# x2 normalised by ScalarE in place, and the row loops written out, in a gated linear attention and FFN kernel

## The chip, the cores and the metric

The kernel runs on one core of a Trainium2 chip. The metric is the device time of one execution in microseconds (us). Engines are named as in the profile: PE (TensorE matmuls), PEld (its weight loads), DVE (VectorE), ACT (ScalarE), POOL (GpSimd) and SP (SyncE, which issues most transfers).

## What is computed

The input is `x` of shape (4, 512, 128): four batch rows of 512 tokens. Each row goes through a gated linear attention block, a layer norm, a five-matrix feed-forward block (FFN) and another layer norm. Cut to what matters:

```python
state = state * gate[..., None] + vt[..., None] * kt[..., None, :]     # scan over 512 tokens
out_t = einsum('bhvk,bhk->bhv', state, qt)
...
out = (out - mu) / sqrt(var + 1e-05) * gamma + beta
attn = (out * silu(x @ Wg)) @ Wout
x2 = layernorm(x + attn)
h = silu(tlin(x2, w1_w, w1_s)) * tlin(x2, w2_w, w2_s)
h = gelu(tlin(h, h1_w, h1_s))
h = gelu(tlin(h, h2_w, h2_s))
out = layernorm(x2 + tlin(h, w3_w, w3_s))
```

## The kernel before

The program is written by hand for each engine: every engine has its own list of instructions, and semaphores join them. An engine takes its list strictly in order, so a waiting instruction holds all that stand behind it. Matrix products are split into a rounded part (`_hi`) and a rest (`_lo`), so ACT rounds a tensor, DVE or POOL makes the rest, and PE multiplies both.

The four batch rows overlap: in step `a` (a = 1, 2, 3) PE, ACT, DVE and POOL finish the attention of row `a` and, between its pieces, run the FFN of row `f = a - 1`. Ahead of the steps stands a prologue that projects all rows and runs the attention of row 0 alone; behind them stands the FFN of row 3. The names and lines that matter here, in the order of one step:

- The attention's end: DVE adds the last partial sums (`last_sums`, L1123), PE centers and transposes them (L601, L595), DVE applies the gate (`apply_gate`, L1165) and takes token statistics, POOL makes `o_rstd` (L390, a power), PE projects (L616), and DVE adds the residual from `x_tok` into the PSUM bank `A[0]` and takes the statistics of x1 (`add_x`, L1175 to L1179). POOL makes `r_rstd` (L390).
- x2: DVE normalises `A[0]` tile by tile into a buffer `x2` (`x2_normalise`, L1140, four instructions). PE transposes it (`transpose_x2`, L622), ACT rounds the transpose (`round_x2`, L913), DVE makes the rest (`rest_of_x2`, L1191). Later ACT copies `x2` into `x_tok`, the residual's buffer (`keep_x2`, L906), from where DVE adds it to the FFN's output (`add_x2`, L1216).
- The FFN of row f meanwhile: PE's second hidden layer (`ffn_hidden` L673, `ffn_hidden_rest` L683; blocks 0 to 3), for each block two gelus on ACT (`ffn_gelu`, L938 for the rounded one, L941 for the full one), a rest on DVE (`rest`, L1210), then the last matrix (`ffn_out_hi` L692, which needs all four L938; `ffn_out_rest` L699, which needs all four rests). `transpose_x2` stands between these two on PE. In the text "gelu(2,3)" is the gelu pair of layer 2, block 3.
- Then ACT loads the table of silu (L988), scales the FFN's output (`scale_y`, L946), and the first layer of row a's FFN runs (`ffn_in` L649/L654, silu L922, product L1198, rounding L928), while DVE begins the scan of row a + 1 (`scan` L1104, `read_out` L1115) on operands that PE transposed (`transpose_u`, L588).

In the prologue's end a flag decides between two copies of the PE program, one with and one without the weights' rests: PE counts (`count_lo`, L734), DVE turns the count into a flag (`flag_lo`, L1232), PE loads the flag into a register (L852) and branches. All of PE's work of the steps stands behind that branch; it begins with `transpose_x2(0)`.

Steps 1 and 2 are a hardware loop of two passes on each of PE, ACT, DVE and POOL (`Fori`); step 3 is written out behind it. SP stores rows 0 to 2 in a loop of three passes. Inside a loop a wait's number depends on the loop register.

## Time and profile before

| what | us |
|---|---|
| runs shown, median of 3 | 197.07 (195.88 to 199.62) |
| the profiled execution, its own time | 196.7 |
| its span, first to last instruction | 194.9 |
| around the span (196.7 - 194.9) | 1.8 |

The times inside the program are microseconds from the span's start. A row of a timeline gives start, duration, engine, line, operation, operands, count, and in brackets how long the engine had been idle and what ended that. PEclk is the granted clock of TensorE as a share of full speed (1.00 is 2.4 GHz, 0.50 is 1.2 GHz).

### The profile page before, as it was taken

The numbers are of one execution on the slowest core, as the hardware profiler recorded it, in microseconds if no ns is written. First come the engines' busy times: TensorE is split into PE (matmuls) and PEld (weight loads), VectorE is DVE, ScalarE is ACT, GpSimd is POOL, SyncE is SP. The second block draws the span as 40 slices with busy tenths as digits, with TensorE's granted clock in tenths as the row PEclk, the third lists the DMA queues.
The fourth block names the chain that finished last, engine by engine and source line by source line (L and its number), as shares of the span: only waits on it lengthen the run. The fifth ranks groups of instructions, "written<-read, shape, count | busy, mean of one in ns | idle before, by whom it ended". The sixth has DMA issues, their size and how long they took to land.

```text
span 194.9 us, 2750 instructions
## 1 busy us (share of the span) xinstructions
PE 162.5 (83%) x790; PEld 124.5 (64%) x790; DVE 147.9 (76%) x301; ACT 117.1 (60%) x188; POOL 113.2 (58%) x94
## 2 busy tenths in 40 slices
PE   1859988889079999899999879999996998799940
PEld 1637766669067786687778668578774876476730
DVE  1398986977637999898999997989999785703351
ACT  4534467996015745178774546667553779888723
POOL 8979699929501869585187859609684221661012
PEclk9999999999757999999999999999999999999995
DMA  4999700000000000000000001000000100001101
GB/s 121 323 408 414 260 3 0 0 2 2 3 3 0 3 2 0 0 0 5 0 0 0 0 0 54 0 0 0 0 0 3 54 2 0 0 0 29 30 0 54
DMA packets 6191, 8.65 MB, mean 44 GB/s; under 512 B 513, under 2 KB 5026, under 8 KB 5666
## 3 DMA queue, kind: packets, MB, share of 16 engines
q1 hardware_dynamic: 5602, 5.60, 9.0%
q0 software_dynamic: 576, 2.88, 3.8%
q8 instruction: 7, 0.11, 0.2%
q14 instruction: 6, 0.05, 0.1%
HBM read 7.43 MB, written 1.05 MB: 44 GB/s over the span
## 4 chain that ended last, share of the span: by engine, by line
PE 29%; DVE 15%; issue 5%; ACT 5%; POOL 4%; DVEq 1%; POOLq 0%; ACTq 0%
PE ffn L683 9%; PE ffn L673 9%; DVE state L1104 3%; PE att L588 2%; DVE y L1115 2%; DVE y L1120 2%; DVE f_lo L1210 1%; PE ffn L649 1%; DVE o_acc L1123 1%; PE att L601 1%; POOL u_tok L369 1%; PE ffn L654 1%; ACT f_hi L938 1%; ACT full L922 1%; PE att L572 1%
## 5 line engine op out<-in xcount | busy, mean ns | idle before, releaser
L413 POOL TENSOR_TENSOR f_lo<-full,f_hi 128x512 fp32r<-128x512 f32 x20 | 26.0, 1312 | 34.6 <-ACT f_hi L928 18.6
L1104 DVE TENSOR_TENSOR_SCAN state<-gate,att 128x512 f32<-128x512 f32 x32 | 38.3, 1209 | 3.0 <-PE att L588 3.0
L938 ACT ACTIVATE f_hi<-ffn,vec_cols 128x512 fp32r<-128x512 f32 x32 | 22.0, 689 | 27.5 <-PE ffn L683 27.4
L673 PE MATMUL ffn<-f_hi,h_hi 128*128 128x512 f32 x128 | 36.6, 404 | 1.7 <-ACT f_hi L928 1.3
L683 PE MATMUL ffn<-f_lo,h_hi 128*128 128x512 f32 x128 | 35.6, 399 | 0.0
L673 PEld LDWEIGHTS ffn<-f_hi,h_hi 128*128 128x128 f32 x128 | 23.5, 188 | 8.7 <-ACT f_hi L928 2.9
L1210 DVE TENSOR_TENSOR f_lo<-ffn,f_hi 128x512 fp32r<-128x512 f32 x28 | 18.9, 685 | 12.4 <-ACT ffn L941 11.4
L683 PEld LDWEIGHTS ffn<-f_lo,h_hi 128*128 128x128 f32 x128 | 23.9, 188 | 5.8 <-DVE f_lo L1210 0.4
L369 POOL TENSOR_TENSOR u_tok<-kv_tok 128x1024 f32<-128x1024 f32 (+1 forms) x12 | 27.3, 2281 | 0.4 <-issue 0.4
L385 POOL TENSOR_TENSOR o_acc<-o_acc,y 128x512 f32<-128x512 f32 x16 | 20.7, 1291 | 7.4 <-DVE y L1115 7.2
L1115 DVE TENSOR_TENSOR y<-att,state 128x512 f32<-128x512 f32 x32 | 21.1, 669 | 0.0
L588 PE MATMUL att<-ident,u_tok 128*128 128x128 f32 x128 | 19.4, 287 | 0.0
L588 PEld LDWEIGHTS att<-ident,u_tok 128*128 128x128 f32 x128 | 16.4, 149 | 3.4 <-DVE state L1104 1.2
L941 ACT ACTIVATE ffn<-ffn,vec_cols 128x512 f32<-128x512 f32 x24 | 15.9, 662 | 0.8
L572 PE MATMUL att<-q_hi,rep 128*128 128x512 f32 (+1 forms) x32 | 14.7, 460 | 0.7 <-DVE y L1115 0.7
L922 ACT ACTIVATE full<-ffn,vec_cols 128x512 f32<-128x512 f32 x16 | 11.0, 688 | 6.5 <-PE ffn L654 5.1
L649 PE MATMUL ffn<-x_hi,w_hi 128*128 128x512 f32 x32 | 14.1, 442 | 0.8 <-DVE full L1198 0.5
L654 PE MATMUL ffn<-x_lo,w_hi 128*128 128x512 f32 x32 | 13.4, 418 | 0.2 <-DVE x_lo L1191 0.2
L573 PE MATMUL att<-q_lo,rep 128*128 128x512 f32 (+1 forms) x32 | 12.9, 403 | 0.0
L1198 DVE SCALAR_TENSOR_TENSOR full<-ffn,vec_cols,full 128x512 f32<-128x512 f32 x12 | 8.8, 747 | 3.7 <-ACT full L922 3.3
L390 POOL TENSOR_TENSOR o_rstd<-o_var,half_neg 128x4 f32<-128x4 f32 x4 | 5.0, 1249 | 8.3 <-DVE o_var L1136 8.2
L421 POOL TENSOR_TENSOR h_lo<-h_raw,h_hi 128x1024 fp32r<-128x1024 f32 x4 | 9.5, 2380 | 0.1
(162 smaller groups left out, 310.3 us busy)
## 6 DMA issues: line engine op xcount, KB each, us to landing
h_raw<-in_hT SPq DMA_DIRECT2D x2, 1024.0 KB, 12.7
h_hi<-in_hT POOLq DMA_DIRECT2D x2, 1024.0 KB, 12.1
x_tok<-in_x SPq DMA_DIRECT2D x4, 256.0 KB, 5.9
out<-out_tok SPq DMA_DIRECT2D x3, 256.0 KB, 2.3
w_raw<-in_w12T SPq DMA_DIRECT2D x1, 512.0 KB, 5.5
w_hi<-in_w12T POOLq DMA_DIRECT2D x1, 512.0 KB, 9.1
xT_raw<-in_xT SPq DMA_DIRECT2D x1, 256.0 KB, 2.7
proj_raw<-in_proj SPq DMA_DIRECT2D x2, 128.0 KB, 2.4
```

The lines of the kernel that those rows point to most:

```text
L369: nc.gpsimd.tensor_tensor(u_tok[:, j].rearrange("p k (h v) -> p k h v", v=DH), v_b.unsqueeze(1).to_broadcast([P, DH, HEADS, DH]), k_b.unsq ...
L385: nc.gpsimd.tensor_tensor(o_acc[:], first, y[:, k % 4], ALU.add).then_inc(summed, 1)
L413: nc.gpsimd.tensor_tensor(lo[:, o], full_block(layer, o), hi[:, o].bitcast(F32), ALU.subtract).then_inc(pool_rested, 1)
L572: nc.tensor.matmul(q_bank(b, k)[:], rep[:, k], q_hi[:, b], start=True, stop=False)
L588: last = nc.tensor.transpose(A[2 + k % 2][:, tile(j)], u_tok[:, j, k], ident[:])
L649: nc.tensor.matmul(bank[:], w12_hi[:, n, tile(o)], x2_hi[:], start=True, stop=False)
L673: nc.tensor.matmul(bank[:], h_hi[:, layer - 1, c, tile(o)], src_hi[:, c], start=(c == 0), stop=False)
L683: last = nc.tensor.matmul(out_bank(layer, o)[:], h_hi[:, layer - 1, c, tile(o)], hidden[layer - 1][1][:, c], start=False, stop=(c == OB - 1))
L938: nc.scalar.activation(hidden[layer][0][:, o], bank[:], ACT.Gelu, scale=scales[:, 1 + layer, o:o + 1]).then_inc(gelu_hi_ready, 1)
L1104: nc.vector.tensor_tensor_scan(state[:, k % 3], gate[:, b], A[2 + k % 2][:], 0.0, ALU.mult, ALU.add).then_inc(scanned, 1)
L1115: nc.vector.tensor_tensor(y[:, k % 4], q_bank(b, k)[:], state[:, k % 3], ALU.mult).then_inc(y_ready, 1)
L1210: nc.vector.tensor_tensor(lo[:, o], full_block(layer, o), hi[:, o].bitcast(F32), ALU.subtract).then_inc(dve_rested, 1)
```

## The change

DVE's four normalising instructions and ACT's copy go. In their place ACT computes x2 as `scale * in + bias`, four instructions, from the PSUM bank straight into the residual's buffer `x_tok`; the scale is `r_rstd`, and the bias `r_shift = -mean * rstd` comes from one small new DVE instruction (`r_minus`) and one small new POOL instruction (`r_shift`). In the steps ACT does this between gelu(2,2) and gelu(2,3); in the prologue behind its last silu. PE's transposes read `x_tok`. All loops over rows are written out on SP, POOL, PE, ACT and DVE, with constants in their waits. Blank lines and comments also go, so line numbers differ. The core of the diff:

```diff
             def r_rstd_of(b):
                 rstd_of(b, r_var, r_var_ready, r_rstd, r_rstd_ready)
+                pool.wait_ge(r_rstd_ready, b + 1)
+                pool.wait_ge(r_minus_ready, b + 1)
+                if b >= 1:
+                    pool.wait_ge(x2_ready, TILES * b)
+                nc.gpsimd.tensor_tensor(r_shift[:], r_minus[:], r_rstd[:], ALU.mult).then_inc(r_shift_ready, 1)
...
-                    last = nc.tensor.transpose(A[1][:, tile(j)], x2[:, j], ident[:])
+                    last = nc.tensor.transpose(A[1][:, tile(j)], x_tok[:, b, j], ident[:])
...
-            def keep_x2(b):
-                act.wait_ge(x2_ready, TILES * (b + 1))
-                nc.scalar.copy(x_tok[:, b], x2[:]).then_inc(x2_kept, 1)
+            def x2_normalise(b):
+                act.wait_ge(r_rstd_ready, b + 1)
+                act.wait_ge(r_shift_ready, b + 1)
+                for j in range(TILES):
+                    nc.scalar.activation(x_tok[:, b, j], A[0][:, tile(j)], ACT.Identity, scale=r_rstd[:, j:j + 1],
+                                         bias=r_shift[:, j:j + 1]).then_inc(x2_ready, 1)
...
                 ffn_gelu(f, 2, 2)
+                x2_normalise(a)
                 ffn_gelu(f, 2, 3)
...
             silu_of_g(3)
+            x2_normalise(0)
             round_x2(0)
...
                 mean_and_variance(b, r_stats, r_stats_ready, r_mv, r_mv_ready, r_var, r_var_ready)
-            def x2_normalise(b):
-                dve.wait_ge(r_rstd_ready, b + 1)
-                if not (isinstance(b, int) and b == 0):
-                    dve.wait_ge(x2T_ready, b)
-                    dve.wait_ge(x2_kept, b)
-                normalise(x2, x2_ready, A[0], r_mv, r_rstd)
+                nc.vector.tensor_scalar(r_minus[:], r_mv[:, :, 0], -1.0, 1.0, ALU.mult,
+                                        ALU.mult).then_inc(r_minus_ready, 1)
...
                 rest(f, 2, 1)
-                x2_normalise(a)
                 rest(f, 2, 2)
...
-            x2_normalise(0)
             flag_lo()
...
-            with dve.Fori(0, B - 2) as i:
+            for i in range(B - 2):
...
-                with pe.Fori(0, B - 2) as i:
+                for i in range(B - 2):
...
-            with act.Fori(0, B - 2) as i:
+            for i in range(B - 2):
...
-            with pool.Fori(0, B - 2) as i:
+            for i in range(B - 2):
...
-            with sp.Fori(0, B - 1) as b:
+            for b in range(B - 1):
```

The order on ACT at the end of the second hidden layer, in the loop's body before (steps 1 and 2; `f_hi` and `ffn` are the gelus' outputs, `x_hi` the rounded x2; the brackets name the semaphores waited for):

```order
L938 ACTIVATE f_hi<-ffn,vec_cols 128x512 [waits hid_ready]
L941 ACTIVATE ffn<-ffn,vec_cols 128x512 [waits gelu_hi_ready]
L936 REGISTER_ALU
L938 ACTIVATE f_hi<-ffn,vec_cols 128x512 [waits hid_ready]
L941 ACTIVATE ffn<-ffn,vec_cols 128x512 [waits gelu_hi_ready]
L909 REGISTER_ALU
L912 ISA [waits x2T_ready]
L913 CAST x_hi<-att 128x512 [waits b_ready]
L988 ACT_TABLE_LOAD
```

The same place of step 1 on ACT now (line numbers of the changed kernel; L849 and L852 are the gelus, L821 the normalising):

```order
L849 ACTIVATE f_hi<-ffn,vec_cols 128x512 [waits hid_ready]
L852 ACTIVATE ffn<-ffn,vec_cols 128x512 [waits gelu_hi_ready]
L821 ACTIVATE x_tok<-att,r_shift,r_rstd 128x128 [waits r_shift_ready,r_rstd_ready]
L821 ACTIVATE x_tok<-att,r_shift,r_rstd 128x128 x3
L849 ACTIVATE f_hi<-ffn,vec_cols 128x512 [waits hid_ready]
L852 ACTIVATE ffn<-ffn,vec_cols 128x512 [waits gelu_hi_ready]
L828 CAST x_hi<-att 128x512 [waits b_ready,x2T_ready]
L894 ACT_TABLE_LOAD
```

Four ACTIVATEs and a wait for POOL's `r_shift` now stand ahead of the last gelu pair, and the register instructions are gone.

The order on DVE at the end of the prologue before (`r_var` is the variance of x1, `lo_flag` the flag for PE's branch):

```order
L1136 TENSOR_TENSOR r_var<-r_mv,eps 128x4 [waits r_mv_ready]
L1341 TENSOR_SCALAR lo_any<-lo_sums 128x6 [waits lo_summed]
L1140 TENSOR_SCALAR x<-att,r_mv,r_rstd 128x128 [waits r_rstd_ready]
L1140 TENSOR_SCALAR x<-att,r_mv,r_rstd 128x128 x3
L1232 TENSOR_SCALAR lo_flag<-att 1x1 [waits lo_count_ready]
L1155 TENSOR_TENSOR x_tok<-ffn,x_tok 128x512 [waits x_loaded1,beta_part_ready,lo_flag_ready]
```

The same place on DVE now:

```order
L1034 TENSOR_TENSOR r_var<-r_mv,eps 128x4 [waits r_mv_ready]
L1069 TENSOR_SCALAR r_minus<-r_mv 128x4
L1214 TENSOR_SCALAR lo_any<-lo_sums 128x6 [waits lo_summed]
L1111 TENSOR_SCALAR lo_flag<-att 1x1 [waits lo_count_ready]
L1047 TENSOR_TENSOR x_tok<-ffn,x_tok 128x512 [waits x_loaded1,beta_part_ready,lo_flag_ready]
```

The flag no longer stands behind the four normalising instructions and their wait for POOL's `r_rstd`; one small instruction more stands ahead of it.

## Rows read from the trace of the kernel before

**Rows 1.** Page, busy time of each engine and its share of the span.

```profile
PE 162.5 (83%) x790; PEld 124.5 (64%) x790; DVE 147.9 (76%) x301; ACT 117.1 (60%) x188; POOL 113.2 (58%) x94
```

**Rows 2.** Timeline of DVE, PE and ACT at the prologue's end.

```profile
49.25 1.36 DVE L1140 TENSOR_SCALAR x<-att,r_mv,r_rstd 128x128 f32<-128x128 f32 x4 [1.04 <-POOL r_rstd L390]
50.53 0.14 DVE L1232 TENSOR_SCALAR lo_flag<-att 1x1 int32<-1x1 f32 x1
...
48.60 0.44 PE L734 MATMUL att<-ones,lo_any 128*1 128x1 f32 x12
55.02 1.12 PE L622 MATMUL att<-ident,x 128*128 128x128 f32 x4 [5.98 <-issue]
...
56.18 0.59 ACT L913 CAST x_hi<-att 128x512 fp32r<-128x512 f32 x1 [9.38 <-PE att L622]
```

**Rows 3.** Timeline of ACT, end of layer 2 in steps 1, 2 and 3.

```profile
87.63 0.66 ACT L941 ACTIVATE ffn<-ffn,vec_cols 128x512 f32<-128x512 f32 x1
88.79 0.69 ACT L938 ACTIVATE f_hi<-ffn,vec_cols 128x512 fp32r<-128x512 f32 x1 [0.49 <-PE ffn L683]
...
123.13 0.69 ACT L938 ACTIVATE f_hi<-ffn,vec_cols 128x512 fp32r<-128x512 f32 x1 [0.49 <-PE ffn L683]
...
157.37 0.66 ACT L941 ACTIVATE ffn<-ffn,vec_cols 128x512 f32<-128x512 f32 x1
158.52 0.69 ACT L938 ACTIVATE f_hi<-ffn,vec_cols 128x512 fp32r<-128x512 f32 x1 [0.49 <-PE ffn L683]
```

**Rows 4.** Timeline of PE: the last matrix's rests in steps 1 and 2.

```profile
90.22 1.23 PE L699 MATMUL ffn<-f_lo,w_hi 128*128 128x512 f32 x4
...
125.21 1.61 PE L699 MATMUL ffn<-f_lo,w_hi 128*128 128x512 f32 x4
```

**Rows 5.** Timeline of ACT in row 3: four normalising instructions and the next gelu.

```profile
177.03 1.64 ACT L953 ACTIVATE out_tok<-out_tok,e_shift,e_rstd 128x128 f32<-128x128 f32 x4
178.57 0.67 ACT L938 ACTIVATE f_hi<-ffn,vec_cols 128x512 fp32r<-128x512 f32 x1
```

**Rows 6.** Timeline of POOL (steps 1, 2, 3) and ACT (step 2).

```profile
87.08 1.01 POOL L390 TENSOR_TENSOR r_rstd<-r_var,half_neg 128x4 f32<-128x4 f32 x1 [0.77 <-DVE r_var L1136]
...
114.84 0.20 POOL L403 TENSOR_TENSOR e_shift<-e_minus,e_rstd 128x4 f32<-128x4 f32 x1 [0.16 <-POOL e_rstd L390]
115.41 2.15 POOL L369 TENSOR_TENSOR u_tok<-kv_tok 128x1024 f32 x1 [0.37 <-issue]
...
122.65 1.01 POOL L390 TENSOR_TENSOR r_rstd<-r_var,half_neg 128x4 f32<-128x4 f32 x1 [0.94 <-DVE r_var L1136]
...
156.63 1.01 POOL L390 TENSOR_TENSOR r_rstd<-r_var,half_neg 128x4 f32<-128x4 f32 x1 [3.22 <-DVE r_var L1136]
...
115.23 1.65 ACT L953 ACTIVATE out_tok<-out_tok,e_shift,e_rstd  x4 [2.41 <-POOL e_shift L403]
```

**Rows 7.** Timeline of ACT and PE around the copy of step 1.

```profile
101.56 0.62 ACT L906 COPY x_tok<-x 128x512 f32 x1
102.23 0.69 ACT L938 ACTIVATE f_hi<-ffn,vec_cols 128x512 fp32r<-128x512 f32 x1
...
101.10 1.09 PE L683 MATMUL ffn<-f_lo,h_hi 128*128 128x512 f32 x4
```

**Rows 8.** Windows: busy us of each engine (count), then granted clock, DMA share, GB/s.

```profile
51.00:51.50 0.50, 0.00 (x0) 0.00 (x0) 0.50 (x2) 0.00 (x0) 0.30 (x1) 0.50 0.00 0
```

**Rows 9.** Timeline of PE: first-layer stage of rows 0 and 2, first and last.

```profile
55.93 1.91 PE L588 MATMUL att<-ident,u_tok 128*128 128x128 f32 x8
...
65.59 1.30 PE L673 MATMUL ffn<-f_hi,h_hi 128*128 128x512 f32 x4
...
126.66 1.04 PE L588 MATMUL att<-ident,u_tok 128*128 128x128 f32 x8
...
134.86 1.32 PE L673 MATMUL ffn<-f_hi,h_hi 128*128 128x512 f32 x4
```

**Rows 10.** Timeline of PE: idle ahead of the centering in the prologue.

```profile
39.91 0.66 PE L595 MATMUL att<-ident,o_acc 128*128 128x128 f32 x4 [1.81 <-DVE o_acc L1123]
```

More of the change, by code:

```diff
@@ L123, in gla_ffn_kernel @@
         r_rstd = sb("r_rstd", [P, TILES])
-        x2 = sb("x2", [P, TILES, HID])
+        r_minus = sb("r_minus", [P, TILES])
+        r_shift = sb("r_shift", [P, TILES])
         SLOTS = 3
@@ L215, in gla_ffn_kernel @@
         x2T_ready = sem("x2T_ready")
-        x2_kept = sem("x2_kept")
+        r_minus_ready = sem("r_minus_ready")
+        r_shift_ready = sem("r_shift_ready")
         x2_hi_ready = sem("x2_hi_ready")
@@ L285, in q_bank @@
         def q_bank(b, k):
-            first_row = isinstance(b, int) and b == 0
+            first_row = b == 0
             return A[k % 2 if first_row else 1 - k % 2]
@@ L377, in sum_over_k @@
                     if k == 1:
-                        if not (isinstance(b, int) and b == 0):
+                        if b >= 1:
                             pool.wait_ge(oT_ready, b)
@@ L396, in r_rstd_of @@
                 rstd_of(b, r_var, r_var_ready, r_rstd, r_rstd_ready)
+                pool.wait_ge(r_rstd_ready, b + 1)
+                pool.wait_ge(r_minus_ready, b + 1)
+                if b >= 1:
+                    pool.wait_ge(x2_ready, TILES * b)
+                nc.gpsimd.tensor_tensor(r_shift[:], r_minus[:], r_rstd[:], ALU.mult).then_inc(r_shift_ready, 1)
             def e_rstd_of(b):
@@ L558, in replicate_q @@
                 if k == 0:
-                    if isinstance(b, int) and b == 0:
+                    if b == 0:
                         pe.wait_ge(q_lo_ready, 1)
@@ L563, in replicate_q @@
                 elif k == 1:
-                    if isinstance(b, int) and b == 0:
+                    if b == 0:
                         pe.wait_ge(kv_copied, 1)
@@ L577, in transpose_u @@
                     pe.wait_ge(u_ready, TILES * (b + 1))
-                    if not (isinstance(b, int) and b == 0):
+                    if b >= 1:
                         pe.wait_ge(o_stats_ready, TILES * b)
                 elif k == 1:
-                    if isinstance(b, int) and b == 0:
+                    if b == 0:
                         pe.wait_ge(z_log_ready, 1)
@@ L638, in ffn_in @@
                     pe.wait_ge(x2_hi_ready, b + 1)
-                    if isinstance(b, int) and b == 0:
+                    if b == 0:
                         pe.wait_ge(beta_part_added, B)
@@ L902, in fold_beta @@
                 nc.scalar.activation(wout_beta[:], wout[:], ACT.Identity, scale=beta_col).then_inc(wout_beta_ready, 1)
-            def keep_x2(b):
-                act.wait_ge(x2_ready, TILES * (b + 1))
-                nc.scalar.copy(x_tok[:, b], x2[:]).then_inc(x2_kept, 1)
+            def x2_normalise(b):
[4 more added lines that the diff above has]
+                                         bias=r_shift[:, j:j + 1]).then_inc(x2_ready, 1)
             def round_x2(b):
                 act.wait_ge(x2T_ready, b + 1)
-                if not (isinstance(b, int) and b == 0):
+                if b >= 1:
                     act.wait_ge(b_ready, OB * b)
@@ L974, in first_layer @@
                 nc.scalar.preload_act_table_set(GELU_SET)
-                keep_x2(b)
                 for o in range(OB):
@@ L1041, in _ @@
             nc.scalar.preload_act_table_set(GELU_SET)
-            keep_x2(0)
             for o in range(OB):
                 ffn_gelu(0, 1, o)
-            with act.Fori(0, B - 2) as i:
+            for i in range(B - 2):
                 step(i + 1, i, True)
@@ L1074, in outer_product @@
                 dve.wait_ge(kv_copied, 2 * b + j // 2 + 1)
-                if not (isinstance(b, int) and b == 0):
+                if b >= 1:
                     dve.wait_ge(uT_ready, DH * b)
@@ L1101, in scan @@
                     dve.wait_ge(y_ready, DH * b + k - 2)
-                elif not (isinstance(b, int) and b == 0):
+                elif b >= 1:
                     dve.wait_ge(y_ready, DH * b)
@@ L1111, in read_out @@
                     dve.wait_ge(summed, (DH - 3) * b + max(k - 4, 1))
-                elif not (isinstance(b, int) and b == 0):
+                elif b >= 1:
                     dve.wait_ge(summed, (DH - 3) * b)
@@ L1136, in mean_and_variance @@
                 nc.vector.tensor_tensor(var[:], mv[:, :, 1], eps[:], ALU.add).then_inc(var_ready, 1)
-            def normalise(dst, dst_ready, bank, mv, rstd):
-                for j in range(TILES):
-                    nc.vector.tensor_scalar(dst[:, j], bank[:, tile(j)], mv[:, j, 0:1], rstd[:, j:j + 1],
-                                            ALU.subtract, ALU.mult).then_inc(dst_ready, 1)
             def o_token_stats(b):
@@ L1159, in apply_gate @@
                 dve.wait_ge(centered, b + 1)
-                if isinstance(b, int) and b == 0:
+                if b == 0:
                     dve.wait_ge(silu_g_ready, 1)
-                if not (isinstance(b, int) and b == 0):
+                if b >= 1:
                     dve.wait_ge(r_ready, b)
@@ L1171, in add_x @@
                 dve.wait_ge(o_rstd_ready, b + 1)
-                if isinstance(b, int) and b == 0:
+                if b == 0:
                     dve.wait_ge(beta_part_added, 1)
@@ L1179, in add_x @@
                 mean_and_variance(b, r_stats, r_stats_ready, r_mv, r_mv_ready, r_var, r_var_ready)
-            def x2_normalise(b):
-                dve.wait_ge(r_rstd_ready, b + 1)
-                if not (isinstance(b, int) and b == 0):
-                    dve.wait_ge(x2T_ready, b)
-                    dve.wait_ge(x2_kept, b)
-                normalise(x2, x2_ready, A[0], r_mv, r_rstd)
+                nc.vector.tensor_scalar(r_minus[:], r_mv[:, :, 0], -1.0, 1.0, ALU.mult,
+                                        ALU.mult).then_inc(r_minus_ready, 1)
             def rest_of_x2(b):
@@ L1214, in add_x2 @@
                 dve.wait_ge(y_tok_ready, b + 1)
-                dve.wait_ge(x2_kept, b + 1)
                 nc.vector.tensor_tensor(out_tok[:, b].rearrange("p j c -> p (j c)"), Y_BANK[:],
@@ L1373, in _ @@
                 dve.wait_ge(y_tok_ready, B + h)
-                dve.wait_ge(x2_kept, B)
                 nc.vector.tensor_tensor(out_tok[:, last_row, pair].rearrange("p j c -> p (j c)"),
```

## The prediction

> **What bounds the kernel now.** I read the page's busy shares first, then the timelines of ACT, PE, DVE and POOL at each place where x2 is made, then the waits there, then the windows with the granted clock. The busy shares [rows 1] show that no engine is the bound throughout: PE is busy 83% of the span, DVE 76%. The bound changes along the program. At the prologue's end everything waits for one branch: DVE writes the flag at 50.53 us, PE's first transpose of x2 starts at 55.02 after 5.98 us of idle, and ACT waits 9.38 us for that transpose [rows 2]. In the second hidden layer of each step PE sets the pace and ACT follows it: ACT sits idle for 0.49 us before each gelu pair, and what ends that is PE's L683 [rows 3]. Behind gelu(2,3) stand the last matrix, the rounding of x2 and then the whole next stage, in which DVE scans and PE's operands wait for one another; what is late at gelu(2,3) is late there.
>
> **Sum against which execution.** The profiled execution took 196.7 us (span 194.9 and 1.8 around it), 0.2% below the median of 197.07. I add and subtract from 196.7.
>
> **The prologue: the flag moves forward.** Before, L1232 stands on DVE behind the four normalising instructions, which wait 1.04 us for POOL's `r_rstd` and take 1.36 us [rows 2]. What the flag itself needs is PE's count, done at 48.60 + 0.44 = 49.04 [rows 2]. With the normalising gone from DVE it can start at about 49.1 instead of 50.53, which is 1.4 us earlier. The added `r_minus` is a small instruction like L1232 (0.14 us [rows 2]) and ends before PE's count does. From the flag's end (50.67) to PE's first transpose are 4.35 us; I keep these, as nothing in the change touches that load and branch, so PE starts at about 53.6. ACT's four new instructions must be done by then. ACT has been idle since before 47 us (56.18 - 9.38 = 46.80 [rows 2]), and its inputs come from `r_rstd`, which ended just before L1140's start at 49.25; with 0.6 us for `r_shift` and the handovers (below) and 1.65 us for the four, x2 is there by 51.5. It is hidden. All four compute engines wait at this branch, so the gain counts in full: **-1.4 us** (bounds: 0, if something else holds PE, and -2.9, if the clock also comes back sooner, below).
>
> **The steps: four instructions ahead of gelu(2,3).** The four ACTIVATEs with a scale and a bias pointer look like those that normalise the output: 1.64 us for four, and the next gelu starts 178.57 - 177.03 = 1.54 us after the first of them [rows 5]. They now stand between gelu(2,2) and gelu(2,3). PE's list has all four gelus of layer 2 ahead of `transpose_x2` (L692 needs them), so PE cannot use x2 earlier than gelu(2,3) allows, and the rests behind gelu(2,3) hold L699. In step 1 L699 ends at 90.22 + 1.23 = 91.45, which is 2.66 us after gelu(2,3) began at 88.79 [rows 3, 4]. So the delay of gelu(2,3) is the delay of the step.
>
> When can ACT begin? It needs `r_shift`: POOL's `r_rstd` (1.01 us), a handover, a small product and a handover to ACT. The output's normalising shows the same chain: `e_shift` starts 0.16 us behind its power, takes 0.20, and ACT begins at 115.23, 0.19 later [rows 6]. That is 1.01 + 0.16 + 0.20 + 0.19 = 1.56 us from the start of `r_rstd`, with register instructions of the loops in between; written out I take 1.4.
> - Step 1: gelu(2,2) ends at 87.63 + 0.66 = 88.29 [rows 3]; `r_shift` arrives at 87.08 + 1.4 = 88.48 [rows 6], and somewhat sooner without the loop's register work on DVE, so I take 88.3. Then gelu(2,3) begins at 88.3 + 1.54 = 89.84 instead of 88.79: **+1.05**.
> - Step 2: here x2 was already late, as POOL's chain starts late: L699 ends at 125.21 + 1.61 = 126.82 [rows 4], 3.69 us behind gelu(2,3) at 123.13 [rows 3]. POOL loses 0.37 us ("issue") at the turn of its loop, ahead of L369 at 115.41 [rows 6], which holds `o_rstd` and then `r_rstd`. Without it `r_rstd` starts at 122.65 - 0.4 = 122.25, ACT at 123.65, gelu(2,3) at 125.19, and L699 ends 2.66 later at 127.85: **+1.0**.
> - Step 3 (written out before as well): `r_shift` at 156.63 + 1.4 = 158.03 [rows 6], gelu(2,2) ends at 157.37 + 0.66 = 158.03 [rows 3], gelu(2,3) begins at 159.57 instead of 158.52: **+1.05**.
>
> Together **+3.1**. Bounds: the copy and the gelus of one 128x512 block take 0.62 to 0.69 us [rows 3, 7], so four quarters cannot cost less than about 0.7; less the 0.49 of idle that is 0.2 per step, +0.6 in all. Above: 1.56 for the handover and 1.65 for the four give 1.5 per step, +4.5 in all. I take the value from the normalising rows, since these have the same form.
>
> **What comes at nothing.** ACT's copy (0.62 us) goes in each row. In step 1 it ends at 102.18, and the gelu behind it starts at 102.23; but PE's L683, which that gelu also needs, ends at 101.10 + 1.09 = 102.19 [rows 7]. PE is late next, so nothing is gained. DVE's normalising (1.36 us a step) goes too, but behind it stand rests that now wait for the later gelu(2,3); this is counted in the 2.66. `r_shift` also delays POOL's last outer product by some 0.4 us; PE's L588 needs that product, but stands behind L699, which is later by more. Bounds for these together: -0.5 to +0.5.
>
> **Loops written out.** What the trace shows of a loop's turn is the 0.37 us on POOL [rows 6], already used; steps 1 and 2 run in the loops and step 3 outside, and ACT's idle before gelu(2,3) is 0.49 us in all three [rows 3]. So waits on registers cost nothing on that path, and I count no more.
>
> A rule speaks for more: the Trainium skill's "Runtime: NRT & Kernel Launch", section "Instruction fetch mechanics", says that a taken branch whose target is outside the fetched pages stalls for a fetch, and that kernels therefore prefer full unrolling. By that rule each turn of a loop could stall; the 0.37 us of POOL's turn is far below the 4.35 us from the flag to PE's first transpose, so at the loops the trace does not bear it out.
>
> **Sum:** 196.7 - 1.4 + 1.05 + 1.0 + 1.05 = **198.4 us**, +0.9% on the profiled execution and +0.7% on the median.
>
> **Rivals.**
> 1. *The ACT work is hidden, and the prologue's gain stays.* For: ACT is busy only 60% [rows 1], and x2 comes off DVE. Against: the idle just there is 0.49 us, and PE's list needs gelu(2,3) first. Time: 196.7 - 1.4 = 195.3.
> 2. *The clock falls at the new wait (slower).* PE now waits at L692 for the late gelu(2,3), about 1.4 us in steps 1 and 3 and up to 1.9 in step 2, and soon again for the last rest. In the prologue the clock was at 0.50 at 51.0, two microseconds after PE's count ended (its work there is tiny) [rows 8]. Price: the stage from L588 to the first L673 took 65.59 - 55.93 = 9.66 us for row 0, begun at the low clock, and 134.86 - 126.66 = 8.20 in step 2 without it [rows 9], so 1.5 us each time. Against: an idle of 1.81 us at 38 us was not followed by a low clock: the four 128x128 products behind it took 0.66 us, where four at the low clock took 1.12 [rows 2, 10]. It decides when PE stands idle for more than that. Falling once gives 199.9, in all three steps 198.4 + 4.5 = 202.9, which is slower by 2.9%.
> 3. *The flag is not what holds PE.* If PE's start stays at 55.02, the gain is 0: 199.8. For: the idle is marked "issue". Against: the flag stands directly ahead of it.
> 4. *The loops' turns cost more than is seen.* If one turn hid as much as PE's branch (4.35 us), 198.4 - 4.35 = 194.1; together with rival 1 it would be 191.0. This is how the rule of the Trainium skill named above would show.
>
> In the other direction the low clock after the branch may end sooner, since PE restarts 1.4 us earlier; that is worth at most another 1.5 us.
>
> **How the numbers follow.** Chances: forecast 0.55; rival 1 0.15; rival 2 0.14; rival 3 0.10; rival 4 0.06. A measurement of this kernel can tell about 2% from no change, so the borders are 193.1 and 201.0 us. Below 193.1 lie most of rival 4 with rival 1, and some scatter: 0.07. Above 201.0 lies rival 2 with two or three falls and the upper bounds of the steps (198.4 + 1.4) with rival 3: 0.13. The rest is 0.80. The range runs from 195.0 (rival 1 and a little) to 201.5 (the upper bounds with one fall); it leaves out rival 4 and the repeated fall.
>
> **What would show it.** Right: the flag near 49.1, PE's first transpose near 53.6; in each step four ACTIVATEs between the gelus, gelu(2,3) about 1 us later against gelu(2,2)'s end than before, ACT's idle of 0.49 us there gone; PE idle before the last L692; DVE with about 5 us less busy time and no gain from it. Wrong: gelu(2,3) late without L699 and the rounding being late; a granted clock of 0.50 in a step; PE's first transpose still at 55.0; steps 1 and 2 shorter by more than 0.4 us at a place where only a loop's turn was.

## The result, and the profile after

The changed kernel takes 198.13 us (median of 30 runs, 196.83 to 199.14) and the kernel before 196.83 (30 runs, 195.88 to 200.04). The ratio is 1.0063, with a 95% interval of 1.0046 to 1.008: 0.6% slower, well inside the 2% of "no change". The forecast was 198.4. Ratios leave out executions that were disturbed; medians hold all.

The profiled execution after has a span of 195.8 us, 0.9 more than before. First the page, busy time and share, after:

```profile
PE 161.7 (83%) x790; PEld 124.6 (64%) x790; DVE 142.8 (73%) x289; ACT 120.3 (61%) x200; POOL 114.8 (59%) x98
```

Against [rows 1] DVE has lost 5.1 us and ACT has gained 3.2, and the kernel is no faster for it. Why is read at the places where x2 is made. The prologue's end after, timelines of DVE, PE and ACT:

```profile
48.67 0.16 DVE L1069 TENSOR_SCALAR r_minus<-r_mv 128x4 f32<-128x4 f32 x1
49.72 0.15 DVE L1111 TENSOR_SCALAR lo_flag<-att 1x1 int32<-1x1 f32 x1 [0.81 <-PE att L655]
...
49.24 0.44 PE L655 MATMUL att<-ones,lo_any 128*1 128x1 f32 x12
54.18 1.12 PE L552 MATMUL att<-ident,x_tok 128*128 128x128 f32 x4 [4.50 <-issue]
...
50.22 1.50 ACT L821 ACTIVATE x_tok<-att,r_shift,r_rstd 128x128 f32<-128x128 f32 x4 [2.78 <-POOL r_shift L345]
55.33 0.59 ACT L828 CAST x_hi<-att 128x512 fp32r<-128x512 f32 x1 [3.61 <-PE att L552]
```

The flag now follows PE's count at once (count done at 49.24 + 0.44 = 49.68, flag at 49.72). From the flag's end to PE's first transpose are 54.18 - 49.87 = 4.31 us, as the 4.35 before. PE's idle fell from 5.98 [rows 2] to 4.50, and the four ACTIVATEs of row 0 lie beside it, done at 51.72.

The same place of the steps, ACT after (steps 1, 2 and 3):

```profile
86.25 0.66 ACT L852 ACTIVATE ffn<-ffn,vec_cols 128x512 f32<-128x512 f32 x1
87.56 1.50 ACT L821 ACTIVATE x_tok<-att,r_shift,r_rstd 128x128 f32<-128x128 f32 x4 [0.65 <-POOL r_shift L345]
88.95 0.70 ACT L849 ACTIVATE f_hi<-ffn,vec_cols 128x512 fp32r<-128x512 f32 x1
...
123.25 1.50 ACT L821 ACTIVATE x_tok<-att,r_shift,r_rstd 128x128 f32<-128x128 f32 x4 [0.78 <-POOL r_shift L345]
124.63 0.70 ACT L849 ACTIVATE f_hi<-ffn,vec_cols 128x512 fp32r<-128x512 f32 x1
...
158.07 1.50 ACT L821 ACTIVATE x_tok<-att,r_shift,r_rstd 128x128 f32<-128x128 f32 x4
159.44 0.71 ACT L849 ACTIVATE f_hi<-ffn,vec_cols 128x512 fp32r<-128x512 f32 x1
```

and PE there:

```profile
89.70 0.51 PE L615 MATMUL ffn<-f_hi,w_hi 128*128 128x512 f32 x1 [1.64 <-ACT f_hi L849]
90.40 1.22 PE L622 MATMUL ffn<-f_lo,w_hi 128*128 128x512 f32 x4
...
125.38 0.51 PE L615 MATMUL ffn<-f_hi,w_hi 128*128 128x512 f32 x1 [1.76 <-ACT f_hi L849]
126.08 1.22 PE L622 MATMUL ffn<-f_lo,w_hi 128*128 128x512 f32 x4
...
160.20 0.50 PE L615 MATMUL ffn<-f_hi,w_hi 128*128 128x512 f32 x1 [0.90 <-ACT f_hi L849]
```

The gelu behind the four starts 1.37 to 1.39 us after the first of them; the 0.49 us that ACT waited for PE [rows 3] is gone; now PE waits for ACT ahead of the last L615. In steps 1 and 2 ACT also waits, 0.65 and 0.78 us for POOL; in step 3 it doesn't. POOL and DVE after, at the end of step 1's attention, and POOL's powers in step 2:

```profile
81.28 1.94 POOL L334 TENSOR_TENSOR o_rstd<-o_var,half_neg 128x4 f32<-128x4 f32 x1 [1.92 <-DVE o_var L1034]
86.18 1.01 POOL L334 TENSOR_TENSOR r_rstd<-r_var,half_neg 128x4 f32<-128x4 f32 x1 [0.84 <-DVE r_minus L1069]
87.27 0.20 POOL L345 TENSOR_TENSOR r_shift<-r_minus,r_rstd 128x4 f32<-128x4 f32 x1
...
81.12 1.23 DVE L981 TENSOR_TENSOR u_tok<-kv_tok 128x1024 f32<-128x1024 f32 x1
83.32 1.13 DVE L1064 SCALAR_TENSOR_TENSOR att<-att,o_rstd,x_tok 128x128 f32<-128x128 f32 x4 [0.98 <-POOL o_rstd L334]
...
116.97 1.93 POOL L334 TENSOR_TENSOR o_rstd<-o_var,half_neg 128x4 f32<-128x4 f32 x1
121.86 1.01 POOL L334 TENSOR_TENSOR r_rstd<-r_var,half_neg 128x4 f32<-128x4 f32 x1 [0.84 <-DVE r_minus L1069]
```

`o_rstd` takes 1.94 us where `r_rstd`, the same instruction, takes 1.01. The kernel before had, at the same place:

```profile
82.88 1.02 POOL L390 TENSOR_TENSOR o_rstd<-o_var,half_neg 128x4 f32<-128x4 f32 x1 [2.14 <-DVE o_var L1136]
...
83.07 1.23 DVE L1080 TENSOR_TENSOR u_tok<-kv_tok 128x1024 f32 x1 [0.27 <-issue]
```

There DVE stood idle for 0.27 us ahead of its product (`outer_product`, of the next row), and POOL's power began 0.19 earlier than the product. After, the product begins 0.16 ahead of the power. With the loops written out, the order of the two starts in step 1 has turned round. In step 2 nothing turned: there the product was already 0.16 ahead in the kernel before, and the power already took 1.93, as it does after:

```profile
117.66 1.93 POOL L390 TENSOR_TENSOR o_rstd<-o_var,half_neg 128x4 f32<-128x4 f32 x1
...
117.50 1.21 DVE L1080 TENSOR_TENSOR u_tok<-kv_tok 128x1024 f32 x1
```

Step 3 has no such product, and `o_rstd` takes 1.01 there before and after. I call the long power the collision.

**Stretches.** To compare traces I divide each at PE's rows: the end of the count, the first transpose of x2 (x2T), and in each step the start of the centering matmul (L533; L601 before) and the end of the last rest of W3 (L622; L699 before). "Step" is from the one to the other, "stage" from there to the next centering. In us, worked out from the timelines of PE, one profiled execution a row (e1 to e9 are the experiments below; e7's is its slowest, 206.78 us):

| run | count to x2T | x2T to step 1 | step 1 | stage | step 2 | stage | step 3 |
|---|---|---|---|---|---|---|---|
| before | 5.98 | 23.78 | 12.65 | 21.69 | 13.68 | 21.71 | 12.66 |
| after | 4.50 | 23.24 | 14.20 | 21.35 | 14.33 | 21.35 | 13.47 |
| e1 loops | 6.23 | 22.91 | 12.95 | 21.37 | 13.06 | 21.35 | 12.65 |
| e2 ACT | 4.82 | 22.89 | 13.91 | 21.71 | 16.18 | 22.12 | 13.48 |
| e3 flag | 4.62 | 23.11 | 12.82 | 21.70 | 13.80 | 21.70 | 12.66 |
| e4 DVE | 4.96 | 22.91 | 12.94 | 21.37 | 13.07 | 21.36 | 12.65 |
| e5 late | 5.05 | 23.38 | 14.28 | 21.35 | 14.39 | 21.35 | 13.47 |
| e6 held | 6.54 | 22.92 | 14.21 | 21.35 | 15.54 | 21.71 | 13.46 |
| e7 double | 4.54 | 23.57 | 17.06 | 22.15 | 16.65 | 21.76 | 15.75 |
| e8 | 4.82 | 23.44 | 13.15 | 21.35 | 13.26 | 21.37 | 12.65 |
| e9 clear | 4.50 | 23.62 | 13.47 | 21.36 | 13.59 | 21.35 | 13.47 |

After against before: -1.48 at the flag, -0.54 behind it, +1.55, -0.34, +0.65, -0.36 and +0.81 make +0.29. The count ends 0.64 later in the trace after (49.68 against 49.04); over the eleven traces that end lies anywhere from 49.04 to 50.61, whatever the edit, so that is scatter of the load phase. The stretch from x2T to step 1, in which the clock comes back, lies anywhere from 22.89 to 23.78, and the -0.54 is as likely scatter. Count to x2T is 4.50 to 5.05 with the flag first and 5.98 to 6.54 with the flag behind the normalising. Together +0.93, the spans' difference.

### The profile page after: what moved, and what is told of

It is laid out like the page before. It is cut to its first block and busy times, and to the rows that moved or that the text cites. A ratio compares the mean times of both kernels' runs of the same rounds, so it can differ in the third digit from the quotient of the medians.

```text
span 195.8 us, 2486 instructions
## 1 busy us (share of the span) xinstructions
PE 161.7 (83%) x790; PEld 124.6 (64%) x790; DVE 142.8 (73%) x289; ACT 120.3 (61%) x200; POOL 114.8 (59%) x98
## 3 DMA queue, kind: packets, MB, share of 16 engines
HBM read 7.43 MB, written 1.05 MB: 43 GB/s over the span
## 5 line engine op out<-in xcount | busy, mean ns | idle before, releaser
L849 ACT ACTIVATE f_hi<-ffn,vec_cols 128x512 fp32r<-128x512 f32 x32 | 22.1, 690 | 28.8 <-PE ffn L607 28.8
L315 POOL TENSOR_TENSOR u_tok<-kv_tok 128x1024 f32<-128x1024 f32 x12 | 27.0, 2255 | 0.1
L522 PE MATMUL att<-ident,u_tok 128*128 128x128 f32 x128 | 19.9, 292 | 0.0
L852 ACT ACTIVATE ffn<-ffn,vec_cols 128x512 f32<-128x512 f32 x24 | 15.9, 662 | 0.8
L506 PE MATMUL att<-q_hi,rep 128*128 128x512 f32 x32 | 15.0, 468 | 0.7 <-DVE y L1015 0.7
L507 PE MATMUL att<-q_lo,rep 128*128 128x512 f32 x32 | 12.9, 403 | 0.0
L334 POOL TENSOR_TENSOR o_rstd<-o_var,half_neg 128x4 f32<-128x4 f32 x4 | 5.9, 1477 | 8.2 <-DVE o_var L1034 8.1
```

What stands on the lines that cost most here:

```text
L315: nc.gpsimd.tensor_tensor(u_tok[:, j].rearrange("p k (h v) -> p k h v", v=DH), v_b.unsqueeze(1).to_broadcast([P, DH, HEADS, DH]), k_b.unsq ...
L506: nc.tensor.matmul(q_bank(b, k)[:], rep[:, k], q_hi[:, b], start=True, stop=False)
L522: last = nc.tensor.transpose(A[2 + k % 2][:, tile(j)], u_tok[:, j, k], ident[:])
L849: nc.scalar.activation(hidden[layer][0][:, o], bank[:], ACT.Gelu, scale=scales[:, 1 + layer, o:o + 1]).then_inc(gelu_hi_ready, 1)
L852: nc.scalar.activation(full_block(layer, o), bank[:], ACT.Gelu, scale=scales[:, 1 + layer, o:o + 1]).then_inc(gelu_ready, 1)
```

## The experiments

Ratios are against the kernel before on the same chip; the changed kernel stands at 1.0063.

**e1: the loops alone.** The kernel before with its five loops written out.

```diff
-            with dve.Fori(0, B - 2) as i:
+            for i in range(B - 2):
```

(the same on SP, POOL, PE and ACT)

> The kernel before with its five row loops written out, x2 still normalised by DVE. My theory: written-out waits let DVE's first scan behind each step start about 0.35 us sooner (twice), POOL's chain in step 2 starts 0.6 us sooner and x2, which was late there, with it; in step 1 DVE's product now gets ahead of POOL's o_rstd and holds it (1.9 us instead of 1.0), which costs 0.3. Sum about -1.0 us against the kernel before. Rival (the loops cost nothing): 0. The flag and PE's first transpose of x2 stay 4.3 us apart and where they were in both.

Measured: 195.85, ratio 0.9934 [0.991, 0.9959], 1.07 less than before's 196.92 there. Each stage is 0.3 to 0.4 shorter (table), step 2 is 0.62 shorter, and step 1 is 0.30 longer. The 0.30 is the collision of product and power, which comes to step 1 with the loops alone (e1, POOL):

```profile
83.45 1.94 POOL L390 TENSOR_TENSOR o_rstd<-o_var,half_neg 128x4 f32<-128x4 f32 x1 [1.93 <-DVE o_var L1136]
```

One place in the stage where the gain can be read is DVE's first scan of the next row, which waits for PE's transposes of `u_tok`. Before, in step 1 (PE, then DVE):

```profile
91.29 1.04 PE L588 MATMUL att<-ident,u_tok 128*128 128x128 f32 x8
...
92.19 2.33 DVE L1104 TENSOR_TENSOR_SCAN state<-gate,att 128x512 f32<-128x512 f32 x2 [0.29 <-PE att L588]
```

and after:

```profile
91.46 1.03 PE L522 MATMUL att<-ident,u_tok 128*128 128x128 f32 x8
...
92.10 2.33 DVE L1004 TENSOR_TENSOR_SCAN state<-gate,att 128x512 f32<-128x512 f32 x2
```

The scan starts 0.90 us behind the first transpose in the loop and 0.64 written out (0.63 in e1). In step 2 it is 0.90 and 0.64 again. So the loop's waits, with the register instructions that go with them, do lie on the path; which of the two costs the time isn't shown.

**e2: ScalarE's normalising alone.** The change without the written-out loops (PE's loop is still written out, the other four are kept).

```diff
-            for i in range(B - 2):
+            with dve.Fori(0, B - 2) as i:
```

(the changed kernel's lines on DVE, ACT, POOL and SP, back to those of before)

> The changed x2 alone: ACT normalises in place, the loops of POOL, ACT, DVE and SP are kept (only PE's is written out, as its transposes now read x_tok by row). My theory: the flag is 1.4 us sooner and with the earlier clock the prologue's end is up to 2.0 us sooner; gelu(2,3) is later by 1.2 in step 1, L699 by 1.4 in step 2 and 0.8 in step 3, as the handover from POOL keeps its 1.56 us: sum +1.4 to +2.0 against the kernel before. Rival (the loops do nothing): the same as the changed kernel, +1.2.

Measured: 199.73, ratio 1.0136 [1.0109, 1.0162], +2.8: about 1 more than expected. The stages are again 21.7 and more, as in every run with loops. Step 1 is 13.91 in place of 14.20: with DVE's and POOL's loops kept, the collision stays away there (`o_rstd` 1.02). The miss is step 2 (16.18). PE in e2 there:

```profile
125.69 0.50 PE L699 MATMUL ffn<-f_hi,w_hi 128*128 128x512 f32 x1 [2.08 <-ACT f_hi L948]
126.03 0.92 PE L629 MATMUL att<-ident,x_tok 128*128 128x128 f32 x4
126.60 2.06 PE L706 MATMUL ffn<-f_lo,w_hi 128*128 128x512 f32 x4
```

The four rests took 2.06 us, where the changed kernel's took 1.22 at 126.08. The windows of e2 (busy us of PE, PEld, DVE, ACT, POOL, then the granted clock) say why:

```profile
124.00:126.00 2.00, 0.31 (x1) 0.27 (x2) 0.00 (x0) 1.97 (x6) 1.44 (x1) 1.00 0.00 0
126.00:128.00 2.00, 2.00 (x8) 1.71 (x7) 1.01 (x2) 1.25 (x3) 0.00 (x0) 0.54 0.00 0
128.00:130.00 2.00, 2.00 (x11) 1.77 (x10) 0.56 (x2) 1.63 (x2) 0.00 (x0) 0.61 0.00 0
```

Behind an idle of 2.08 us the clock was granted at half, 1.2 GHz: rival 2 of the prediction, in one step.

**e3: the flag alone.** The kernel before with `flag_lo()` ahead of DVE's normalising of row 0.

```diff
-            x2_normalise(0)
             flag_lo()
+            x2_normalise(0)
```

> The kernel before with two lines exchanged: DVE writes the flag ahead of normalising row 0. My theory (all engines wait for PE's branch): -1.4 us, up to -2.0 where the clock also rises sooner. Rival (something else holds PE): 0.

Measured: 196.32, ratio 0.998 [0.9947, 1.0012]: no gain that the medians show, where 1.4 was expected. The trace shows it: PE starts 4.62 us behind the count in place of 5.98. The twelve executions lie in two groups, seven at a mean granted clock of 0.977 or 0.978 with 195.0 to 196.4, five at 0.952 to 0.965 with 196.6 to 197.8. On that chip the nine executions of the kernel before at 0.975 to 0.977 have a median of 196.54; the seven have 195.35, 1.2 less. The five have 197.64 where the eight of before at 0.959 to 0.965 have 197.21. So the second group hides the gain; why it came so often isn't shown.

**e4: loops and flag, DVE still normalising.** e1 and e3 together, and DVE writes x2 straight into `x_tok`, so that ACT's copy goes too.

```diff
-            keep_x2(0)
...
-                normalise(x2, x2_ready, A[0], r_mv, r_rstd)
+                normalise(x_tok[:, b], x2_ready, A[0], r_mv, r_rstd)
```

> Loops written out, flag ahead of row 0's normalising, and DVE normalises straight into x_tok, so the copy on ACT goes without ACT taking the normalising. My theory: e1 and e3 add up and the copy is worth nothing: -2.4 to -3.0 us against the kernel before, that is some 4 us under the changed kernel, the price of ACT's four instructions ahead of gelu(2,3). Rival (DVE's 1.4 us per step are as late there as ACT's): no more than 1.5 us under the changed kernel.

Measured: 193.98, ratio 0.985 [0.9823, 0.9878]: the fastest of all, 1.5% under the kernel before and about 4 us under the changed one. Against e1 only the flag's stretch differs by more than 0.02 in the table (4.96 for 6.23), so the copy is worth nothing, as expected. From this kernel to the changed one only the normalising differs. In the table that is 14.20 - 12.94, 14.33 - 13.07 and 13.47 - 12.65 = 1.26, 1.26 and 0.82, together 3.3 of the 4. The collision stands in steps 1 and 2 of both kernels (1.94 and 1.93 us in e4 too), yet against step 3 those steps are 0.3 and 0.4 longer in e4, and 0.7 and 0.9 in the changed kernel, where ACT waits for POOL's result.

**e5: the collision, first try.** The changed kernel with DVE's product behind `add_x`.

```diff
-                if follows:
-                    outer_product(a + 1, LATER_U_ON_DVE)
                 add_x(a)
+                if follows:
+                    outer_product(a + 1, LATER_U_ON_DVE)
```

> The changed kernel with VectorE's product of the next row (outer_product(a + 1)) put behind add_x in attention_end. Theory (VectorE's 128x1024 product, which starts 0.16 us ahead of GpSimd's o_rstd in steps 1 and 2 of the changed kernel, stretches it from 1.02 to 1.94 us, and add_x, the mean, r_rstd and the four ACTIVATEs follow that late): o_rstd is back near 1.0 us in both steps, ScalarE's first ACTIVATE waits on nothing or starts some 0.7 earlier against the row's centering matmul, the stretch from that matmul to the last transpose-product of the third layer falls from 14.20 to about 13.7 in step 1 and from 14.33 to about 13.6 in step 2, and the time is 0.8 to 1.4 under the changed kernel, about 197.0 where that has 198.1. Rival (the long o_rstd is covered, or the product, now later, is itself what GpSimd's sums wait for): within 0.4 of the changed kernel, 197.8 to 198.5.

Measured: 198.42, ratio 1.005 [1.0016, 1.0084], steps as in the changed kernel. By the numbers the rival won, but not for its reason. POOL and DVE in e5:

```profile
82.91 1.02 POOL L334 TENSOR_TENSOR o_rstd<-o_var,half_neg 128x4 f32<-128x4 f32 x1 [1.93 <-DVE o_var L1034]
86.89 2.00 POOL L334 TENSOR_TENSOR r_rstd<-r_var,half_neg 128x4 f32<-128x4 f32 x1 [0.83 <-DVE r_minus L1069]
...
86.80 1.22 DVE L981 TENSOR_TENSOR u_tok<-kv_tok 128x1024 f32<-128x1024 f32 x1
```

The product now starts 0.09 us ahead of `r_rstd`, and that takes 2.00 in its turn (1.99 in step 2). The collision had only moved; its price stayed open, and e9 asked again.

**e6: the flag held back.** The changed kernel with the flag behind the normalising, as before.

```diff
             nc.vector.tensor_scalar(lo_any[:], lo_sums[:], 0.0, 1.0, ALU.not_equal, ALU.mult).then_inc(lo_any_ready, 1)
+            dve.wait_ge(x2_ready, TILES)
             flag_lo()
```

> The changed kernel with one wait added: VectorE waits for all four x2 tiles of row 0 ahead of lo_flag(0), so that the flag stands where the order of before has it, behind the normalising. Theory (PE's first transposes of row 0 wait for the flag and for nothing else): the flag starts at about 51.7 in place of 49.7, PE's wait ahead of it grows from 0.8 to about 2.8, the whole program behind it moves by 1.4 to 2.0, and the time is 199.5 to 200.2 where the changed kernel has 198.1; up to 200.7 where PE's longer wait also keeps the clock low for longer. Rival (PE is held by something else beside the flag, such as x2 itself or the code of the next part): within 0.5 of the changed kernel.

Measured: 201.17, ratio 1.0191 [1.0138, 1.0244], 3.0 over the changed kernel; expected were 1.4 to 2.0, or up to 2.6 with the clock. DVE and PE in e6:

```profile
51.83 0.15 DVE L1111 TENSOR_SCALAR lo_flag<-att 1x1 int32<-1x1 f32 x1 [2.85 <-ACT x_tok L821]
...
56.30 1.11 PE L552 MATMUL att<-ident,x_tok 128*128 128x128 f32 x4 [6.54 <-issue]
...
127.20 0.56 PE L615 MATMUL ffn<-f_hi,w_hi 128*128 128x512 f32 x1 [1.77 <-ACT f_hi L849]
128.26 2.06 PE L622 MATMUL ffn<-f_lo,w_hi 128*128 128x512 f32 x4
```

PE's count ends at 49.76. The flag starts 51.83 - 49.76 = 2.07 us behind that in place of 0.04, and PE 6.54 in place of 4.50: 2.03 and 2.04 more, so PE goes with the flag, one for one. In step 2 the clock fell behind an idle of 1.77 us (granted clock 0.50 in the window from 128 to 130), and that step and its stage are 1.21 + 0.36 = 1.57 longer. From x2T to step 1 it is 0.32 shorter. That fall was not expected.

**e7: the four twice.** The changed kernel with the normalising ACTIVATEs of steps 1 to 3 issued twice, the first set into a scratch buffer.

```diff
+                if b >= 1:
+                    for j in range(TILES):
+                        nc.scalar.activation(yT[:, tile(j)], A[0][:, tile(j)], ACT.Identity, scale=r_rstd[:, j:j + 1],
+                                             bias=r_shift[:, j:j + 1])
```

> The changed kernel with ScalarE's four normalising ACTIVATEs issued twice in steps 1 to 3, the first set into the scratch yT; work is repeated and none is left out. Theory (the four stand with their whole duration ahead of the gelu that PE waits for): the next gelu starts 1.4 to 1.5 later in each step, PE's wait ahead of the third layer's last block rises from 1.64, 1.76 and 0.90 by the same, and the time is 198.1 + 3 x 1.4 = 202.3 (201.8 to 202.8). Where PE's waits of some 3 us also bring its granted clock down, as one of 2.08 us did in the run with ScalarE's normalising alone, each step costs 0.8 to 1.5 more: 204.5 to 206.5. Rival (ScalarE's work there lies beside other waits, and the time came from elsewhere): 198 to 199.5.

Measured: median 204.76, ratio 1.0274 [1.0196, 1.0351]; six executions at 201.7 and 202.5 (mean granted clock 0.969), 204.6 and 205.0 (0.948 and 0.941), 206.7 and 206.8 (0.922). The first two are the plain price, 3.6 and 4.4 over the changed kernel for the 4.2 expected; the others fit the branch with the clock. The trace is of the slowest: behind PE's idles of 3.07, 3.19 and 2.31 us the four L622 took 2.06 us in each step. ACT in step 3 of e7, and PE in step 1:

```profile
165.42 1.50 ACT L822 ACTIVATE yT<-att,r_shift,r_rstd 128x128 f32<-128x128 f32 x4
166.79 1.53 ACT L825 ACTIVATE x_tok<-att,r_shift,r_rstd 128x128 f32<-128x128 f32 x4
168.16 0.73 ACT L853 ACTIVATE f_hi<-ffn,vec_cols 128x512 fp32r<-128x512 f32 x1
...
92.10 0.80 PE L615 MATMUL ffn<-f_hi,w_hi 128*128 128x512 f32 x1 [3.07 <-ACT f_hi L853]
```

Each set of four puts the gelu off by 1.37 us, in full.

**e8: e4 with the product behind `add_x`.**

> The kernel of e4 (loops written out, flag first, VectorE normalising straight into x_tok, no copy) with VectorE's product of the next row behind add_x as well. Theory (the product stretches GpSimd's o_rstd wherever it starts first, and the loops written out make it start first): o_rstd near 1.0 in steps 1 and 2, and the time 0.2 to 0.8 under e4, 193.2 to 193.8. Rival (in this kernel the o_rstd is not late, or the moved product delays GpSimd's sums): 193.8 to 195, no gain over e4.

Measured: 195.52, ratio 0.9875 [0.9821, 0.9929]: no gain over e4, the rival's number, but not for its reason. `o_rstd` is back at 1.02 and 1.01 us, and `r_rstd` takes 1.94 and 1.93: the collision has moved as in e5, and steps 1 and 2 are 0.2 longer than in e4. Step 3, with no product, is 12.65 in both; steps 1 and 2 of e4 are only 0.3 to 0.4 above that, so little was to be had. No run clears the collision in e4.

**e9: the collision cleared.** The changed kernel with the product behind the third rest of the last hidden layer.

```diff
-                if follows:
-                    outer_product(a + 1, LATER_U_ON_DVE)
                 add_x(a)
                 rest(f, 2, 0)
                 rest(f, 2, 1)
                 rest(f, 2, 2)
+                if follows:
+                    outer_product(a + 1, LATER_U_ON_DVE)
```

> The changed kernel with VectorE's product of the next row put behind the third rest of the last hidden layer (rest(f, 2, 2)), where VectorE of the changed kernel stands idle for 2.4 us, so that neither o_rstd nor r_rstd of GpSimd has it beside it. In e5, with the product behind add_x, o_rstd went back to 1.02 us and r_rstd took 2.00 in its place, so that e5 didn't tell the price of the collision. Theory (the collision costs what ScalarE waits ahead of its first ACTIVATE in steps 1 and 2, 0.65 and 0.78 us): o_rstd and r_rstd both take 1.0, the four ACTIVATEs follow the gelu before them with no wait, from the centering matmul to the last transposed product of the third layer it is 13.5 in step 1 and 13.5 in step 2 (14.20 and 14.33 in the changed kernel), as it is in step 3, which has no such product (13.47); the time is 1.4 under the changed kernel, 196.7, where that has 198.1 (196.3 to 197.2). Rival (the moved product makes PE wait for its transposes of the next row, or GpSimd's own products take the port from it): the third layer ends earlier, but the stretch from there to the next centering matmul grows from 21.35 by 0.5 or more, and the time is 197.5 to 198.5.

Measured: 196.03, ratio 0.9951 [0.993, 0.9971]: 2.1 under the changed kernel's 198.13, where 1.4 was expected. `o_rstd` and `r_rstd` take 1.01 or 1.02 in both steps; steps 1 and 2 are 13.47 and 13.59, 0.73 and 0.74 shorter, as the theory has it, and the stages keep their 21.36 and 21.35, against the rival. ACT, PE, DVE and POOL of e9 in step 1:

```profile
87.33 0.66 ACT L852 ACTIVATE ffn<-ffn,vec_cols 128x512 f32<-128x512 f32 x1
87.92 1.50 ACT L821 ACTIVATE x_tok<-att,r_shift,r_rstd 128x128 f32<-128x128 f32 x4
...
90.05 0.50 PE L615 MATMUL ffn<-f_hi,w_hi 128*128 128x512 f32 x1 [0.90 <-ACT f_hi L849]
...
88.64 2.20 DVE L981 TENSOR_TENSOR u_tok<-kv_tok 128x1024 f32<-128x1024 f32 x1
...
82.39 1.02 POOL L334 TENSOR_TENSOR o_rstd<-o_var,half_neg 128x4 f32<-128x4 f32 x1 [1.93 <-DVE o_var L1034]
...
87.61 2.14 POOL L315 TENSOR_TENSOR u_tok<-kv_tok 128x1024 f32<-128x1024 f32 x1
```

ACT starts with no wait, and PE's idle of 1.64 is 0.90, as in step 3. The product itself now takes 2.20 us in place of 1.23 beside POOL's own (L315), in time that DVE had to spare but for about 0.1 us in step 2. The 0.6 by which the medians' gain is beyond the trace's isn't settled: e9's executions show a mean granted clock of 0.976 or 0.977 in eleven of twelve, the changed kernel's 0.956 to 0.975.

## Why the prediction came out

The time was right: 198.4 forecast, 198.13 measured. Not every step of it was, and some of the closeness is luck.

| term | forecast | in the trace | runs that bear on it |
|---|---|---|---|
| flag forward | -1.4 | -1.48 | e6: held, PE 2.04 later; e3: -1.36 |
| step 1 | +1.05 | +1.55 | e9: 0.73 of it is the collision, new in this step |
| step 2 | +1.0 | +0.65 | e1: -0.62 from the loops; the collision is in both kernels |
| step 3 | +1.05 | +0.81 | e7: 1.37 for four |
| loops, beyond step 2 | 0 | -0.34 and -0.36 | e1: -1.07 in all |
| clock after the branch | not in the sum | -0.54 | scatter over the eleven traces |

- **The flag** was right in mechanism and size, and rival 3 is refuted by e6. Its -1.4 is not seen whole in medians: in e3 it is 1.2 at the higher granted clock and nothing at the lower.
- **The four ahead of gelu(2,3)** were right in mechanism. The handover from `r_rstd`'s start to ACT was taken as 1.4 and took 1.38 (87.56 - 86.18). The 2.66 us from gelu(2,3) to L699's end were kept: 2.67 in steps 1 and 2 (91.62 - 88.95, 127.30 - 124.63) and 2.68 in step 3. The gelu's delay was taken from rows 5 as 1.54 and was 1.37 to 1.39: that accounts for most of step 3's shortfall. These rows read SBUF, the new ones PSUM.
- **Step 1** failed at "somewhat sooner without the loop's register work on DVE". DVE was sooner, and so its product came ahead of POOL's power; `r_shift` came later against the centering, not sooner. e9 shows the price, 0.73; without it the step is +0.82, as step 3.
- **Step 2** was right in mechanism, and two sizes were off. Behind the centering `r_rstd` started at 121.86 - 112.97 = 8.89 us in place of 122.65 - 113.14 = 9.51, so 0.62 earlier where 0.4 was taken from POOL's turn, and the gelu's delay was 1.38 for 1.54. Together that is 0.38, about the 0.35 by which the term came out lower. The collision adds nothing to this term, as it stood in the kernel before too; clearing it (e9) would have made the step -0.1 (13.59 - 13.68).
- **"So waits on registers cost nothing on that path, and I count no more"** failed. The evidence for it, equal idles of 0.49 us in steps 1 to 3, was taken at a place where ACT waits for PE; it says nothing of DVE's waits in the stages. e1 measured -1.07.
- **Rival 1** (hidden): refuted by e4 and e7. **Rival 4** (loops cost more): a part of it is true, 1.07 and not 4.35. The Trainium skill's "Runtime: NRT & Kernel Launch", section "Instruction fetch mechanics", speaks for it by a fetch stall at a taken branch whose target isn't among the pages at hand; the traces allow that for 0.37 us at POOL's turn (gone in e1, where L369 follows L403 without idle), though register work could be it as well. The rest of what can be read, 0.26 at a wait in each stage, lies within the loop's body, at no turn.
- **Rival 2** (the clock) did not happen in the trace after, at idles of 1.64, 1.76 and 0.90 us, and did in e2, e6 and e7. Its price was right (1.57 in e6, taken as 1.5). Its deciding point was wrong: it was put at an idle longer than 1.81, and in e6 the clock fell behind 1.77, in the changed kernel not behind 1.76. The length of this idle alone does not decide.

So the sum came close because its misses cancel, and that is luck: the steps together are +3.01 for +3.1, with step 1 0.5 over and steps 2 and 3 0.35 and 0.24 under. The loops' unpredicted -0.7 in the stages and the clock's -0.54 pull one way, and the scatter of the start (+0.64) the other way. The last two are matters of which execution was profiled. Between the two profiled executions the change is +0.93, where the sum has +1.7. The medians' +1.3 is more than the +0.29 of the stretches; part of that is that the trace of before was taken at a granted clock of 0.963, while its other executions reach 0.975 to 0.977, but the whole of it isn't shown.

What is shown is the balance of the change: e4 has its loops and its flag and takes 193.98, the ACTIVATEs bring it to 198.1. The gain came from the loops and the flag, and the normalising on ACT at this place of its list costs 4 us, of which e9 gets back 1.5 by the trace and 2.1 by the medians, by moving DVE's product alone. Another place for it on ACT was not tried.

## What to carry to other kernels

Moving work to an engine that is idle on average pays only if its list has room at that place: look for what stands behind the new instructions on that engine and who waits for it. When register work or waits go, look at which engine now starts first wherever DVE and POOL have work at the same time; here a power that had led by 0.19 us came 0.16 behind in step 1, and took 0.9 us longer. Look also for the same collision in the trace before: in step 2 it was there to be seen. Take "costs nothing" for loops only from the engine whose wait ends last in that stage, not from one that waits for another.

## What the runs showed of the hardware

- POOL's 128x4 power takes 1.01 us alone and 1.93 to 2.00 when DVE's 128x1024 product of two SBUF operands started before it, by 0.16 us (changed kernel, step 1; before, step 2) or by 0.09 (e5). It ends 0.87 us after the product in the changed kernel and in e5 (83.22 - 82.35, 88.89 - 88.02), as though it began its work only then. Beside DVE's rests, which take one operand from PSUM, `r_rstd` took 1.01. The Trainium skill's "SBUF — State Buffer", section "Who interferes with whom", says that a VectorE instruction with two SBUF inputs contends with a GpSimd instruction that reads SBUF, and that the order of issue decides which of two blocks. Where DVE's product started first, the traces agree; so they do in e9, where POOL's product started first and DVE's, 1.03 us behind it, took 2.20 and ended 1.09 after it (90.84 - 89.75). Where the power started first (before, 82.88), they don't: the product behind it took its usual 1.23 and did not block.
- The granted clock fell behind idles of PE of 1.77 (e6) and 2.08 us (e2) and not behind 1.76 (changed kernel) or 1.81 (before, [rows 10]). Four transposes and four rests took 0.92 and 2.06 us in e2's step 2, and 0.60 and 1.22 in its step 1.
- Four 128x128 ACTIVATEs with two pointers take 1.50 us from PSUM and put the next gelu off by 1.37 to 1.39; from SBUF 1.64 and 1.54 [rows 5].
